# First attention: shift and turned output in the fillers' bank, fillers in two pieces of six, one shift placed by VectorE, 64 rows

## The diff under test

- S and O leave the ring. They take bank 7 in turn with the fillers, and each waits for the one before it there. P and M alternate in the ring alone.
- A filler is made in two pieces of six matmuls in neighbouring iterations, at fixed places: tile 5 of each phase, tile 12 before phases 2, 4, 5, 6 and 7, and tile 8 of the last phase.
- The maxima of the next phase run one piece further ahead (`BEGUN`, `SOON`), and S comes one tile earlier.
- ScalarE copies one half of the turned maxima, VectorE the other.
- The matmuls of P and M read 64 rows of each half where they read 50; GpSimd clears the rows 32 to 63 of each half in the query tile and the key tile, and the load of the ones waits for that.

```diff
-    KR = ROWS[-1] + HD
+    KR = HALF
...
-    BEGUN, SOON = 3, 4
+    BEGUN, SOON = 4, 5
...
-        if t == T - SOON + 1 and ph + 1 < PHASES:
-            here.append(turn_of("S", ph + 1, 0))
-        if t == LAG + 1 and ph:
-            here.append(turn_of("O", ph - 1, 0))
...
+    begins = [ph * T + 5 for ph in range(PHASES)] + [ph * T - 1 for ph in (2, 4, 5, 6, PHASES - 1)]
+    begins = sorted(begins + [NE - T + 8])
...
     for e in range(NE):
-        room += level
-        if done == len(OPS):
-            spare_taken[e] = f
-            f, done = f + 1, 0
-        elif f < len(spare) and room >= PIECE:
-            spare_at[e] = (f, done, done + PIECE)
-            done, room = done + PIECE, room - PIECE
+        ph, t = divmod(e, T)
+        if t == T - SOON + 1 and ph + 1 < PHASES:
+            plan[e].append(("S", ph + 1, 0, SPARE, latest))
+            latest = ("S", ph + 1, 0)
+        if t == LAG + 1 and ph:
+            plan[e].append(("O", ph - 1, 0, SPARE, latest))
+            latest = ("O", ph - 1, 0)
+        if e in begins:
+            f = FIRST + begins.index(e)
+            spare_at[e], spare_at[e + 1] = (f, 0, PIECE, latest), (f, PIECE, len(OPS), None)
+            spare_taken[e + 2], latest = f, ("F", f, 0)
...
+            sp.wait_ge(s_const, 8)
             for s in range(2):
                 sp.dma_start(k_tile[s * HALF + SHIFT:...], a["ones"][:, 0:NG * CTX]).then_inc(s_ones, 16)
...
             for half in range(2):
                 row = half * HALF + SHIFT
-                pool.memset(q_tile[row:row + 2, :, :], 0.0).then_inc(s_const, 1)
+                for raw in (q_raw, k_raw):
+                    pool.memset(raw[row:row + HALF - SHIFT, :].bitcast(F32), 0.0).then_inc(s_const, 1)
...
-                        for s in range(2):
-                            rows = slice(s * HALF + SHIFT, s * HALF + SHIFT + 2)
-                            act.activation(q_tile[rows, g, ...], psum[rows, bank, :], ACT.Copy).then_inc(s_shc, 1)
+                        rows = slice(SHIFT, SHIFT + 2)
+                        act.activation(q_tile[rows, g, ...], psum[rows, bank, :], ACT.Copy).then_inc(s_shc, 1)
...
+                    elif kind == "S":
+                        g, h = divmod(ph, R // RP)
+                        rows = slice(HALF + SHIFT, HALF + SHIFT + 2)
+                        dve.wait_ge(s_sh, ph + 1)
+                        dve.tensor_copy(q_tile[rows, g, ...], psum[rows, bank, :]).then_inc(s_shc, 1)
```

More of the change, by code:

```diff
@@ L119, in attention0 @@
     for e in range(NE):
-        ph, t = divmod(e, T)
         if e + 1 < NE:
             scores.append(turn_of("P", e + 1, 0))
-        here, upto = [], min(e + 1 + SOON, FILLS * (PHASES - 1))
-        here += [turn_of("M", 1 + k // FILLS, k % FILLS) for k in range(k0, upto)]
+        upto = min(e + 1 + SOON, FILLS * (PHASES - 1))
+        plan.append([turn_of("M", 1 + k // FILLS, k % FILLS) for k in range(k0, upto)])
         k0 = upto
-        if t == T - SOON + 1 and ph + 1 < PHASES:
-            here.append(turn_of("S", ph + 1, 0))
-        if t == LAG + 1 and ph:
-            here.append(turn_of("O", ph - 1, 0))
-        plan.append(here)
     assert k0 == FILLS * (PHASES - 1)
-    closing = turn_of("O", PHASES - 1, 0)
-    AB, YB = ((b, b + 1) for b in RING if b != closing[3])
     K1CH = chunks(CTX, cdiv(CTX, 4))
@@ L138, in attention0 @@
     FIRST, PIECE = 2, 6
-    level = EASE * (len(spare) - FIRST) * len(OPS) / NE
-    spare_at, spare_taken, f, done, room = {}, {}, FIRST, 0, 0.0
+    begins = [ph * T + 5 for ph in range(PHASES)] + [ph * T - 1 for ph in (2, 4, 5, 6, PHASES - 1)]
+    begins = sorted(begins + [NE - T + 8])
+    assert len(begins) == len(spare) - FIRST
+    spare_at, spare_taken, latest = {}, {}, ("F", FIRST - 1, 0)
     for e in range(NE):
-        room += level
-        if done == len(OPS):
-            spare_taken[e] = f
-            f, done = f + 1, 0
-        elif f < len(spare) and room >= PIECE:
-            spare_at[e] = (f, done, done + PIECE)
-            done, room = done + PIECE, room - PIECE
-    assert f == len(spare)
+        ph, t = divmod(e, T)
[9 more added lines that the diff above has]
+            spare_taken[e + 2], latest = f, ("F", f, 0)
+    closing = ("O", PHASES - 1, 0, SPARE, latest)
+    AB, YB = ((b, b + 1) for b in RING[:2])
     ctx = ExitStack()
@@ L160, in attention0 @@
         k_flat = sb("k_flat", [P, 2, CTX], F16)
-        q_tile = sb("q", [P, NG, R * QL], F16)
-        k_tile = sb("k", [P, NG, CTX], F16)
+        q_raw, k_raw = sb("q", [P, NG * R * QL], F16), sb("k", [P, NG * CTX], F16)
+        q_tile, k_tile = (raw[:, :].rearrange("p (g n) -> p g n", g=NG) for raw in (q_raw, k_raw))
         v_all = sb("v", [P, T, G, VW], F32)
@@ L270, in _ @@
                 row = half * HALF + SHIFT
-                pool.memset(q_tile[row:row + 2, :, :], 0.0).then_inc(s_const, 1)
-            pool.wait_ge(s_const, 6)
+                for raw in (q_raw, k_raw):
+                    pool.memset(raw[row:row + HALF - SHIFT, :].bitcast(F32), 0.0).then_inc(s_const, 1)
+            pool.wait_ge(s_const, 8)
             def lower(given, dst, src, scale):
@@ L360, in place_shift @@
                         act.wait_ge(s_sh, ph + 1)
-                        for s in range(2):
-                            rows = slice(s * HALF + SHIFT, s * HALF + SHIFT + 2)
-                            act.activation(q_tile[rows, g, h * COLS:(h + 1) * COLS], psum[rows, bank, :],
-                                           ACT.Copy).then_inc(s_shc, 1)
+                        rows = slice(SHIFT, SHIFT + 2)
+                        act.activation(q_tile[rows, g, h * COLS:(h + 1) * COLS], psum[rows, bank, :],
+                                       ACT.Copy).then_inc(s_shc, 1)
             def take_spare(f):
@@ L503, in take @@
                         maximum(ph, k, bank)
+                    elif kind == "S":
+                        g, h = divmod(ph, R // RP)
+                        rows = slice(HALF + SHIFT, HALF + SHIFT + 2)
+                        dve.wait_ge(s_sh, ph + 1)
+                        dve.tensor_copy(q_tile[rows, g, h * COLS:(h + 1) * COLS], psum[rows, bank, :]).then_inc(s_shc, 1)
                     elif kind == "O":
@@ L509, in _ @@
                     shift(0)
-                else:
-                    take([turn])
+                take([turn])
             for e in range(NE):
@@ L560, in free @@
                     pe.wait_ge(s_shc, 2 * (ph + 1))
+                elif kind == "F":
+                    pe.wait_ge(s_fc, ph + 1)
                 else:
@@ L626, in p_v, with spare_ops @@
                 ins.then_inc(s_pv, 1)
-            def spare_ops(f, a0, b0):
+            def spare_ops(f, a0, b0, last):
                 kind, at = spare[f]
+                if last is not None:
+                    free(*last)
                 if a0 == 0:
-                    wait(pe, s_fc, f)
                     if f == 0 or spare[f - 1][0] != kind:
@@ L674, in _ @@
                 values(len(v_ops) * k // FILLS, len(v_ops) * (k + 1) // FILLS)
-            pe.wait_ge(s_const, 6)
             pe.wait_ge(s_ones, 32)
@@ L678, in _ @@
             pe.wait_ge(s_vc, len(VCH))
-            spare_ops(0, 0, len(OPS))
+            spare_ops(0, 0, len(OPS), None)
             take_turn(opening[FILLS])
-            spare_ops(1, 0, len(OPS) // 2)
+            spare_ops(1, 0, len(OPS) // 2, ("F", 0, 0))
             for turn in opening[FILLS + 1:]:
@@ L684, in _ @@
             score(0)
-            spare_ops(1, len(OPS) // 2, len(OPS))
+            spare_ops(1, len(OPS) // 2, len(OPS), None)
             for e in range(NE):
```

## The computation

```python
x = x + L0_xattn(layernorm(x), ctx)    # 32 heads, 8 key/value heads, 16 wide, 1601 keys   <- the change acts here
x = x + L0_ffn(layernorm(x))           # 64 routed experts of rank 8, top 16
x = x + L1_xattn(layernorm(x), ctx)    # 16 heads, 4 key/value heads, 96 wide, keys: latents and context
x = x + L1_ffn(x)                      # int8 SwiGLU, 1376 wide

def L0_xattn(h, ctx):
    q, k, v = heads(rmsnorm(h) @ wq.T), heads(ctx @ wk.T), heads(ctx @ wv.T)
    scores = q @ repeat(k, 4).T / sqrt(16)
    out = softmax(scores, axis=-1) @ repeat(v, 4)
    return merge(out) @ wo.T
```

## Where the time went without the edit

| what | before |
|---|---|
| time, median of 3 runs | 496.68 us (495.08 to 503.24) |
| the profiled execution's own time | 496.44 us |
| its span on the slowest core (core 5) | 494.7 us |
| spans of the eight cores | 479.9 to 494.7 us |
| busy: TensorE, VectorE, ScalarE, GpSimd | 398.3, 307.2, 264.6, 180.8 us |

### One profiled run, no edit

How to read it: one execution, slowest core, us unless ns; L and a number is a source line. 1 busy time by engine, 2 the same in 40 slices (tenths; PEclk the granted TensorE clock), 3 DMA queues, 4 the chain that set the end, 5 groups by cost and what they waited for, 6 DMA issues and landing times. The chain is left out here.

```text
span 494.7 us, 7367 instructions; the slowest of 8 cores (479.9 to 494.7 us)
## 1 busy us (share of the span) xinstructions
PE 398.3 (81%) x2958; PEld 182.7 (37%) x2958; DVE 307.2 (62%) x439; ACT 264.6 (53%) x390; POOL 180.8 (37%) x178
## 2 busy tenths in 40 slices
PE   0878388988898897989996499888798898877953
PEld 0556123222223231333334255753344454433422
DVE  4869086576657484766025697695627757498254
ACT  2642157466656566667845313536657676765042
POOL 7073252110211211211110591005576787878010
PEclk9999799599979898999999689999989999989778
DMA  7938600000000000000006704000222122432300
GB/s 230 322 128 140 130 1 2 1 1 1 1 1 1 1 2 0 1 1 2 1 0 178 251 0 152 21 1 1 61 80 87 60 86 85 132 119 94 129 1 22
DMA packets 13958, 31.27 MB, mean 63 GB/s; under 512 B 1539, under 2 KB 3869, under 8 KB 13917
## 3 DMA queue, kind: packets, MB, share of 16 engines
q1 hardware_dynamic: 13923, 30.79, 20.9%
HBM read 29.17 MB, written 1.62 MB: 62 GB/s over the span
## 5 line engine op out<-in xcount | busy, mean ns | idle before, releaser
L474 DVE TENSOR_REDUCE a_mpart<-a_ps 128x2 f32<-128x1024 f32 x96 | 114.9, 1222 | 65.0 <-PE a_ps L582 62.4
L395 ACT ACTIVATE a_p<-a_ps 128x1024 f32<-128x1024 f32 (+1 forms) x104 | 105.0, 1023 | 32.6 <-PE a_ps L609 30.4
L1281 POOL TENSOR_TENSOR a_p<-a_p 128x512 f16<-128x512 f32 (+1 forms) x60 | 71.5, 1218 | 36.8 <-ACT a_p L1366 36.7
L623 PE MATMUL a_ps<-a_p,a_v 128*32 128x256 f32 (+1 forms) x832 | 70.2, 412 | 0.4 <-ACT a_o L379 0.2
L1587 PE MATMUL a_ps<-a_p,a_v 128*97 128x512 f16 (+1 forms) x180 | 52.0, 399 | 17.3 <-POOL a_p L1281 16.9
L1420 DVE TENSOR_REDUCE a_mpart<-a_ps 128x1 f32<-128x512 f32 (+1 forms) x64 | 39.9, 637 | 34.5 <-PE a_ps L1546 34.1
L609 PE MATMUL a_ps<-a_q,a_k 50*128 50x512 f16 (+1 forms) x208 | 42.2, 402 | 14.3 <-ACT a_p L395 13.1
L1575 PE MATMUL a_ps<-a_q,a_k 98*128 98x512 f16 (+1 forms) x180 | 50.1, 388 | 0.8 <-ACT a_q L1346 0.8
L302 POOL TENSOR_SCALAR a_last_in<-a_pair_in 32x401 f32<-32x401 f32 (+1 forms) x12 | 6.3, 524 | 114.0 <-ACT a_pair_in L374 113.7
L1365 ACT ACTIVATE a_p<-a_ps 128x512 f32<-128x512 f32 (+1 forms) x60 | 36.2, 604 | 21.0 <-PE a_ps L1575 20.7
L639 PE MATMUL a_ps<-hT,a_wkv 128*128 128x401 f16 (+1 forms) x144 | 34.4, 385 | 9.1 <-DMA a_q<-a_q_parts 8.8
(11 more groups left out here) (237 smaller groups left out, 578.3 us busy)
## 6 DMA issues: line engine op xcount, KB each, us to landing
a_k<-in_ctxT SPq DMA_DIRECT2D x4, 800.5 KB, 13.0
f_wq_in<-in_wq SPq DMA_DIRECT2D x4, 768.0 KB, 14.4
a_stage<-in_wo SPq DMA_DIRECT2D x4, 768.0 KB, 5.7
f_raw<-in_Wd SPq DMA_DIRECT2D x4, 688.0 KB, 4.6
f_raw<-in_Wg SPq DMA_DIRECT2D x5, 512.0 KB, 3.6
f_raw<-in_Wu SPq DMA_DIRECT2D x5, 512.0 KB, 3.7
a_k<-a_k_parts SPq DMA_DIRECT2D x6, 200.1 KB, 7.0
a_v<-in_wq SPq DMA_DIRECT2D x1, 1024.0 KB, 17.3
```

What stands on the lines that cost most here:

```text
L395: act.activation(p_buf[0:n, e % NP, :, :], psum[0:n, bank:bank + 2, :], ACT.Exp, scale=float(HD) ** -0.5).then_inc(s_exp, 1)
L474: ins = dve.tensor_reduce(parts[:, :, m], psum[:, bank:bank + 2, 0:ln], AX, ALU.max)
L623: ins = pe.matmul(oT[row:row + VW, :], v_all[0:n, t, s * NG + g, :], p_buf[0:n, e % NP, s, r * QL:(r + 1) * QL], start=t == 0, stop=t == T ...
L1281: pool.tensor_tensor(p16[0:n, buf, 1, :], p32[0:n, buf, :], p16[0:n, buf, 0, :], ALU.subtract).then_inc(s_plo, 1)
```

## A guess before measuring

TensorE was taken to set the pace in the first attention's loop, at about 22 us a phase, with waits. The sum 12 + 1 - 4 gave 9 us less, 487.5 us, between 481 and 496.

## Timing with the edit

The edit saved 3.5% of the run time.

The changed kernel takes 478.88 us in the median (477.77 to 479.93), the kernel before 497.35 us in the median of four runs; the ratio is 0.9652, interval 0.9625 to 0.9679. The ratio leaves out disturbed executions: in some executions of every kernel the cores of one die take longer at a lower granted clock, and such runs, and two such cores of one profile, are left out of all that follows. The change is 3.5% or about 17 us faster; 9 us were forecast. The slowest core's span goes from 494.7 to 478.1 us.

A forecast was written before the change was run, and what follows sets the result against it.

The forecast's parts named there:

- the rival's risk: First attention's loop: denser TensorE has five more throttled windows, 20 us outweigh the gain, 508 us; slower by over 2%: 0.06.
- a window of 20 us at 0.74: TensorE's clock: a throttled window held 131 matmuls against 164 at 1.00, so each was said to cost 4 us.
- About 12 us leave TensorE's path: Last, 65-row tile of each phase: with S in bank 7, scores wait only for an older maximum; about 12 us saved.
- The halved copy isn't on the path any more: ScalarE's shift copy: halving takes 0.59 us less per phase, but off the path, so not counted in the sum.
- I take back 4 us: VectorE, tiles 7 to 11: its added copy of about 0.6 us costs half a microsecond per phase, 4 us in all.
- 64 rows should cost nothing: Matmuls of P and M: 64 rows in place of 50 at no cost; GpSimd's longer clearing ends before anyone needs it.
- One microsecond was expected from work moved into the last phase: Last phase, no maxima, ScalarE sets the pace: about one and a half filler pieces move there, saving another 1 us.

## Looking back

### Why the prediction was wrong

The forecast was 487.5 us, 481 to 496; measured were 478.88 us. The direction was right. The size was not, and the reasons given for it were mostly wrong. Times of the loop over the key tiles are means of the eight cores.

**The main cause.** The loop fell from 185.8 to 169.0 us: 6.0 us because TensorE has fewer waits (20.8 to 14.8 us without a matmul), and 11.3 us because it no longer runs at half clock (22.6 us at 1.2 GHz before, none after, counted at half their length). On the slowest core the clock fell five times in the loop before, each time 0.4 to 2.1 us behind a wait of TensorE. Shorter waits and 64 rows together ended it: with both copies of the turned maxima on ScalarE the changed kernel had 11.5 us at half clock, with 50 rows 8.1, with both of these 25.2.

**The clock stood in the prediction only as the rival's risk.** It reasoned that a denser TensorE might be throttled more. It is the other way round: the denser loop held 2.4 GHz. The timeline before could have shown it: 3 us after the wait of 2.75 us at a shift, a pair of score matmuls took 0.61 us where it takes 0.39 at the full clock:

```profile
139.81 0.61 PE L609 MATMUL a_ps<-a_q,a_k 50*128 50x512 f16 x2
```

The Trainium skill, "TensorE: Matmul & The Clock Gate", section "What's actually happening", says that "the default state is throttled, and activity releases the throttle"; by that rule, fewer waits give clock back. The traces agree: the mean granted clock from 80 to 140 us rose from 0.90 to 1.00. Leaving this out was the largest miss of the sum, 11.3 us. The price put on it was low as well: a window of 20 us at 0.74 was said to cost 4 us, from counts of matmuls of different lengths; it holds 10.2 us at half clock, which is 5.1 us lost.

**"About 12 us leave TensorE's path": 6.0 did.** Taking the turned maxima out of the ring did free the scores of the last tile, as forecast. But ScalarE keeps the program's order. It waits for the shift's matmuls, copies (from 105.69 us), and only then takes the exponential of tile 10 of the 13 (from 106.31 us), and the next maxima's matmul needs the slot of that tile's scores. So six waits of 1.2 to 2.75 us, 12.3 in all, became six of 1.43 us, 8.6 in all, at another matmul. With the shift alone back in the ring the kernel took 486.13 us against 478.88: that step is worth 5.7 us of the loop, and more than half of it is clock.

**"The halved copy isn't on the path any more": it was worth the most of the three parts undone one at a time.** With both copies on ScalarE the changed kernel took 488.03 to 489.91 us. The wait grew from 1.43 to 2.04 us at each shift, and 11.5 us at half clock came back: 8.7 us for moving 0.6 us per phase. At 50 rows the same step is worth 11 us (loop 183.0 to 172.0).

**"I take back 4 us" for VectorE's copy: it cost nothing.** The maxima's matmuls waited 1.7 us in all for VectorE with and without it, all around the start of the loop. VectorE's copy (697 ns) fell into its own idle time, which is 26.2 us there even after the change.

**"64 rows should cost nothing": they gave 3 us.** With 50 rows in the changed kernel the waits were the same and 8.1 us at half clock came back, loop 172.0 us; with 64 rows alone in the kernel before, the loop fell from 186.1 to 183.0 (six cores). The Trainium skill, "TensorE: Matmul & The Clock Gate", section "Step-by-step: what each phase is for", says for weight loads that "row count K doesn't matter here"; the traces agree for the time of one instruction (94 ns for a weight load at either count, and a median of 387 ns for a score matmul of 50 rows as of 64). What the rows moved was the granted clock. The clearing ended at 13.1 us instead of 10.8, and the loop of the kernel with 64 rows alone began no later.

**The fillers' places.** One microsecond was expected from work moved into the last phase. That phase grew from 16.8 to 19.8 us, about what its three further pieces take (1.08 us each, an iteration of 1.97 us beside one of 0.89), so the work isn't hidden there and little was won. The places alone, in the old kernel (with the longer clearing), made it slower: ratio 1.0115, with 38.0 us at half clock. They and bank 7 for both turns, without shared copy and with 50 rows, gave 1.0030.

**What stays open.** Why fillers in pairs lower the clock of the old loop so much (22.6 to 38.0 us) at equal waits was argued from the gap in the filler work ahead of the shift; no run varied that alone. Whether the rows act on the clock through their number or their place was not tried. Running the maxima one piece further ahead was never undone by itself. Nor was the kernel tried that has the shared copy and 64 rows alone, with the old ring and the fillers spread evenly: with the shift back in the ring and the rest as changed, 11.1 of the loop's 16.8 us remained, so it is not shown that bank 7 and the new places are needed for most of the gain.

### What to carry to other kernels

Price a wait of TensorE at its length plus half of the half-clock time that follows it: here a further 0.6 us of wait at each of seven shifts cost 8.7 us, 1.2 us each. When an engine keeps the program's order, taking a result out of one queue moves the wait to whatever stands behind its copy; look for the next instruction of the copying engine and who needs it. Undo the parts of a change one at a time: here the two smallest, one copy moved and 14 more rows read, were worth 8.7 and 3 us, and the largest, without them, nothing that could be measured.

### What the runs showed of the hardware

- In all eight kernels, loop = 152 to 154 us + time without a matmul + half of the time at half clock (153.7, 154.2, 153.4, 154.1, 153.1, 153.1, 152.4 and 151.7 us are left), though the loops run from 169.0 to 192.0 us.
- At 64 rows the half-clock time in the loop rose with the wait at the shift: none at 1.43 us, 9.0 us at 1.75, 11.5 us at 2.04, 15.9 us with the old ring's waits of up to 2.8 (there the fillers also lie elsewhere). These are means of cores: at 1.75 us single cores had 3.4 to 17.1 us.
- Zero rows added to a matmul raised the granted clock without changing its duration: 8.1 us at half clock became none.
- The loop's figures are of one execution of each kernel; the granted clock of the others agrees. Span times the clock's share not granted, mean of the eight cores, is 28.2 to 37.2 us in 22 executions of the kernel before and 20.3 to 21.2 us in four of the changed one; 22.7 and 22.9 us in two with 50 rows, 22.4 to 24.4 us in three with the shift back in the ring, 25.2 to 25.6 us in three with both copies on ScalarE. In its profile the changed kernel loses all of this outside the loop.
